# A graph network kernel on one core: the first projection with the column of ones written once, and rows laid out as one, features, score

## The chip, the cores and the metric

One NeuronCore of a Trainium2 chip runs the whole program. The metric is the device time of one execution in microseconds (us), lower is better. The kernel before was executed three times; a further execution was recorded by the hardware profiler.

## The reference

Two attention layers over one graph with 6250 nodes, 256 features in 4 heads of 64, and 206250 edges, with a state space scan and a feed-forward part between them. What matters here is how the first layer begins:

```python
h = jnp.maximum(_layernorm(x, axis=-1), 0.0)
...
proj = (x @ gat_w.T).reshape(n, NH, FOUT)
s_src = jnp.sum(proj * gat_a_src, -1)
s_tgt = jnp.sum(proj * gat_a_tgt, -1)
e = jax.nn.leaky_relu(s_src[src] + s_tgt[tgt], 0.2)
exp_e = jnp.exp(e - jnp.max(e))
denom = jax.ops.segment_sum(exp_e, tgt, num_segments=n)
attn = exp_e / (denom[tgt] + 1e-16)
agg = jax.ops.segment_sum(proj[src] * attn[:, :, None], tgt, num_segments=n)
```

In the second and later lines `x` is the `h` of the first. For each edge the kernel needs, by head, the 64 projected features of the source, a 1 (weighted and summed, it gives `denom`) and the source's score `s_src`.

## The kernel before, in words

The program is a sequence of stages. Each is a block in which the five engines run their own instruction lists; all engines meet at a barrier after each stage, and nothing of the next stage starts before it (`end_phase`, line 96 on).

The stage of the change is the **first projection** (lines 189 to 371). The nodes are padded to 49 tiles of 128, in NG = 7 groups of G = 7 tiles. Per group:

- SyncE loads the group's rows of `x` (`load`, L231), stores the normalised rows `hg` (`store`, L238) and the finished rows `rg` (L240). Load and store buffers `xg`, `hg`, `rg` are double, one half for even groups, one for odd ones. The load for group g+2 is issued once group g has been normalised.
- VectorE computes the statistics of the next group (`norm`, L273 to L285), with one square root by ScalarE between, and then, in `rest`, copies the transposed tiles of this group out of PSUM (L291, `psT` to `hT`); at the group's end it takes a maximum over the scores (L293, `smax`).
- ScalarE normalises the next group's seven tiles (`norm`, L315), and then, in `rest`, takes each projected tile out of PSUM: the four target scores into `tgt` (L322), the row of 264 into `rg` (L323).
- TensorE, in `group`, works one tile ahead: two transposes of tile t (L351), then the projection of tile t-1 into one of two PSUM banks `psR`. The projection is three products that accumulate: first a product of a row of ones with the row `unit` (L361; contraction over one partition, it writes the constant 1 into four columns and zeros elsewhere), then two products with the two halves of the weights `w0` (L363). All are float32, and the profile shows two passes for each float32 product, so six passes per tile, and one for each transpose.

The weights `w0` are put together once, before the loop (L258 to L268), from the transposed weights, four columns for the source scores inside the rows and four for the target scores at the end. A row has ROWG = 4 x 66 columns: per head 64 features, the 1, the score. WID = 65 is the part that is weighted and summed later, ROW = 260 its width over the heads.

What orders the work around the change: TensorE's product for tile u waits until VectorE has copied tile u's transposes (`hT_copied`) and ScalarE has emptied the bank two tiles back (`rows_copied`); its transposes wait for `h_ready` and for `hT_copied` two tiles back. At a group's end VectorE runs the whole `norm` of the group after next before it copies the first transposed tile of the next group.

Later stages read the rows: `scores_start` (L1099) takes the score of each gathered row, `weigh` (L1135) multiplies the first 65 columns of each head by the weight, and `aggregate` (L1683 to L1687) divides the 64 features by the sum of the weights. A later stage has a loop like the first projection's: `project` (`turn` L1880, `product` L1886) makes two float32 transposes of 128 columns and two float32 products of 256 columns per tile, seven tiles at a time, and has no third product.

Of the kernel before, what the change touches and what calls it, by code (L numbers as in the profile page):

```python
# [14 lines left out]
ALU = mybir.AluOpType  # L15
# [73 lines left out]
def dyn(start, size):  # L89
    return bass.DynSlice(start, size)  # L90


def build(nc, io):
    ctx = ExitStack()
    with ctx:
# [27 lines left out]
        def sb(name, shape, dt=F32, c=ctx):  # L123
            return c.enter_context(nc.sbuf_tensor(unique(name), shape, dt))
# [37 lines left out]

        x_v = io["x"].rearrange("(g t p) f -> g p t f", t=G, p=P)
        grp = lambda d: d.rearrange("(g t p) f -> g p t f", t=G, p=P)


        with ExitStack() as c:
# [22 lines left out]
        with ExitStack() as c:  # L190
# [1 line left out]
            gatT = sb("gatT", [P, 2, D], F32, c)  # L192
            gat = sb("gat", [P, 2, D], F32, c)
            ablk = sb("ablk", [P, 2, 2 * H], F32, c)
            w0 = sb("w0", [P, 2, ROWG + H], F32, c)
            unit = sb("unit", [1, ROWG + H], F32, c)
            xg = sb("xg", [P, 2, G, D], F32, c)
            hg = sb("hg", [P, 2, G, D], F32, c)
            hT = sb("hT", [P, G, 2, P], F32, c)
# [18 lines left out]
            with nc.Block() as block:  # L218
# [35 lines left out]
                @block.vector  # L254
                def _(dve):
                    link = Chain(dve, dl)
                    dve.memset(ablk[:, :, :], 0.0).then_inc(ablk_zero, 1)
                    link(dve.memset(w0[:, :, :], 0.0))  # L258
                    link(dve.memset(unit[:, :], 0.0))
                    dve.memset(unit[:, 0:ROWG].rearrange("o (h f) -> o h f", h=H)[:, :, F:F + 1], 1.0).then_inc(w0_ready, 1)  # L260
                    by_head = lambda c: w0[:, c, 0:ROWG].rearrange("p (h f) -> p h f", h=H)
                    dve.wait_ge(w_loaded, ONE + 160)
                    for f in range(2):
                        dve.tensor_copy(by_head(f)[:, :, 0:F], gatT[:, f, :].rearrange("p (h f) -> p h f", h=H)).then_inc(w0_ready, 1)
                    dve.wait_ge(v_ready, ONE + 1)
                    for f in range(2):
                        dve.tensor_copy(by_head(f)[:, :, F + 1], psV[:, f * 2 * H:f * 2 * H + H]).then_inc(w0_ready, 1)
                    dve.tensor_copy(w0[:, :, ROWG:ROWG + H], psV[:, 0:4 * H].rearrange("p (c k) -> p c k", c=2)[:, :, H:2 * H]).then_inc(w0_ready, 1)  # L268

                    def norm(g, p, pair):  # L270
                        dve.wait_ge(x_loaded[p], ONE + pair * 16 + 16)
                        for t in range(G):
                            ins = dve.bn_stats(st[:, t, :], xg[:, p, t, :])  # L273
                        link(ins)
                        dve.sem_inc(stats_passed, 1)
                        for t in range(G):
                            ins = dve.bn_aggr(mv[:, t, :], st[:, t, :])
                        link(ins)
                        dve.wait_ge(sqrt_ready, ONE + g)
                        dve.tensor_scalar(sd[:, :], mv[:, :, 1], EPS, None, ALU.add).then_inc(stat_ready, 1)  # L280
                        dve.wait_ge(sqrt_ready, ONE + g + 1)

                        dve.wait_ge(h_ready, ONE + g * G)
                        link(dve.reciprocal(rstd[:, :], sd[:, :]))
                        dve.scalar_tensor_tensor(nmr[:, :], mv[:, :, 0], -1.0, rstd[:, :], ALU.mult, ALU.mult).then_inc(norm_ready, 1)  # L285

                    def rest(g, p):
                        for t in range(G):

                            dve.wait_ge(hT_done, ONE + g * G + t + 1)  # L290
                            dve.tensor_copy(hT[:, t, :, :], psT[:, t % 2, 0:2, :]).then_inc(hT_copied, 1)  # L291
                        dve.wait_ge(rows_copied, ONE + g * G + G)
                        link(dve.tensor_reduce(smax[:, dyn(g, 1), 0:1], rg[:, p, :, :].rearrange("p t (h f) -> p t h f", h=H)[:, :, :, F + 1], AX.XY, ALU.max))  # L293


                    norm(0, 0, 0)
                    with dve.Fori(0, NG // 2) as pair:
                        link.enter(pair, 8)
                        for p in range(2):
                            norm(pair * 2 + p + 1, 1 - p, pair + p)  # L300
                            rest(pair * 2 + p, p)
                    link.leave(NG // 2)
                    rest(NG - 1, 0)

                @block.scalar
                def _(act):
                    def norm(g, p, pair):
                        act.wait_ge(stat_ready, ONE + g + 1)
                        act.activation(sd[:, :], sd[:, :], ACT.Sqrt).then_inc(sqrt_ready, 1)
                        act.wait_ge(norm_ready, ONE + g + 1)  # L310

                        act.wait_ge(h_stored[p], ONE + pair * 16)

                        for t in range(G):
                            act.activation(hg[:, p, t, :], xg[:, p, t, :], ACT.Relu, bias=nmr[:, t:t + 1],  # L315
                                           scale=rstd[:, t:t + 1]).then_inc(h_ready, 1)

                    def rest(g, p, pair):
                        act.wait_ge(row_stored[p], ONE + pair * 16)
                        for t in range(G):  # L320
                            act.wait_ge(proj_done, ONE + g * G + t + 1)
                            act.copy(tgt[:, dyn(g * G + t, 1), :], psR[:, (p + t) % 2:(p + t) % 2 + 1, ROWG:ROWG + H])  # L322
                            act.copy(rg[:, p, t, :], psR[:, (p + t) % 2, 0:ROWG]).then_inc(rows_copied, 1)  # L323

                    norm(0, 0, 0)
                    with act.Fori(0, NG // 2) as pair:
                        for p in range(2):
                            norm(pair * 2 + p + 1, 1 - p, pair + p)
                            rest(pair * 2 + p, p, pair)
                    rest(NG - 1, 0, NG // 2)  # L330

                @block.tensor
                def _(pe):
# [3 lines left out]
                            ins = pe.matmul(psV[:, i * 2 * H:(i + 1) * 2 * H], gat[:, o, i * P:(i + 1) * P], ablk[:, o, :],  # L337
                                            start=(o == 0), stop=(o == 1))
                    ins.then_inc(v_ready, 1)
                    pe.wait_ge(w0_ready, ONE + 6)  # L340

                    def group(g, p):
                        for t in range(G + 1):
# [9 lines left out]
                            if t >= 1:  # L353
                                u = t - 1
                                pe.wait_ge(hT_copied, ONE + g * G + u + 1)

                                if u >= 1:
                                    pe.wait_ge(rows_copied, ONE + g * G + u - 1)
                                else:
                                    pe.wait_ge(rows_copied, ONE + g * G)  # L360
                                pe.matmul(psR[:, (p + u) % 2, 0:ROWG + H], ones[0:1, :], unit[:, :], start=True, stop=False)  # L361
                                for f in range(2):
                                    ins = pe.matmul(psR[:, (p + u) % 2, 0:ROWG + H], hT[:, u, f, :], w0[:, f, :],  # L363
                                                    start=False, stop=(f == 1))
                                ins.then_inc(proj_done, 1)

                    with pe.Fori(0, NG // 2) as pair:
# [644 lines left out]
                                 "scored squares_begun squared ring_seen pen_added tgt_added maxed w_ready prod_ready main_done evac_done").split()}  # L1012
        gathered = [sem(f"gathered{u}", start=0) for u in range(4)]

        heads = lambda rows: rows.rearrange("p t (h f) -> p t h f", h=H)

        class Gat:


# [73 lines left out]
            def scores_start(self, dve, j, p, u, quad):  # L1093
# [2 lines left out]
                self.at_least(dve, "w_ready", j - 1)  # L1096
                self.at_least(dve, "maxed", j - 1)
                dve.sem_inc(e["ring_seen"], 1)
                dve.tensor_tensor(score[:, p, :, :], heads(ring[:, u, :, :])[:, :, :, F + 1], pen_tbl[:, dyn(j, 1), :].rearrange("p a t -> p (a t)")  # L1099
                                  .unsqueeze(2).to_broadcast([P, KT, H]), ALU.add).then_inc(e["pen_added"], 1)  # L1100

            def scores_add(self, dve, j, p):
# [29 lines left out]
            def weigh(self, dve, j, u, a=0, b=KT):  # L1132
                dve.wait_ge(e["w_ready"], ONE + j + 1)
                self.at_least(dve, "main_done", j - 3)
                ins = dve.tensor_tensor(heads(wrow[:, u, a:b, :]), heads(ring[:, u, a:b, :])[:, :, :, 0:WID],  # L1135
                                        self.psW[:, a * H:b * H].rearrange("p (t h) -> p t h", h=H).unsqueeze(3)
                                        .to_broadcast([P, b - a, H, WID]), ALU.mult)
                if b == KT:
# [427 lines left out]
        with ExitStack() as c:  # L1566
# [38 lines left out]
            with nc.Block() as block:  # L1605
# [49 lines left out]
                def _(dve):  # L1655
# [23 lines left out]
                    def aggregate(g, p):  # L1679

                        ag, h = acc[:, dyn(g * G, G), :], hl[:, p, :, :]
                        dve.tensor_scalar(rst7[:, :], rank[:, dyn(g * G, G)], 0, None, ALU.add).then_inc(m["stage_p"], 1)  # L1682
                        link(dve.tensor_scalar(den[:, :, :], heads(ag)[:, :, :, F], guard[:, 0:1], None, ALU.add))  # L1683
                        link(dve.reciprocal(den[:, :, :], den[:, :, :]))
                        link(dve.tensor_tensor(h.rearrange("p t (h f) -> p t h f", h=H),
                                               heads(ag)[:, :, :, 0:F],
                                               den[:, :, :].unsqueeze(3).to_broadcast([P, G, H, F]), ALU.mult))  # L1687
                        dve.wait_ge(m["h0_got"], ONE + g * 16 + 16)
                        link(dve.tensor_tensor(h, h, h0g[:, :, :], ALU.add))
# [478 lines left out]
```

## Time and profile before

| what | value |
|---|---|
| three executions, median | 6461.47 us (6458.0 to 6466.37) |
| profiled execution, its own time | 6460.89 us |
| profiled execution, span of the trace | 6459.1 us |
| TensorE busy | 4486.5 us, 69% of the span |
| VectorE / ScalarE / GpSimd busy | 60% / 41% / 55% |
| first projection, first product to last | 38.6 to 244.9 us |

The busy shares are means over stages with different limits. The page's slices are 161 us long, so the stage of the change covers the first slice and half of the second. A row of the timeline gives the start in us, the duration in us (of all the instructions merged into it), engine, line, operation and tiles, the number of instructions, and in brackets the engine's idle time before it with what ended it.

### The profile page before, as it was taken

How to read it: one execution, taken by the hardware profiler on the slowest of the kernel's cores; microseconds unless marked ns; L12 is line 12 of the kernel's file. 1: busy time of each engine (PE TensorE's matmuls, PEld its weight loads, DVE VectorE, ACT ScalarE, POOL GpSimd, SP SyncE). 2: the span in 40 equal slices, each digit the busy share in tenths (PEclk: the TensorE clock that was granted, in tenths of full speed). 3: DMA queues.
4: the chain of work that ended last, by engine and by line, in shares of the span. 5: the costliest groups of instructions: out<-in, count | busy, mean ns of one | idle time of the engine just before them, and what ended most of it. 6: DMA issues, size and time to landing. Idle time of an engine off the chain costs nothing. (4 is left out here: it accounts for less than half of the span.)

```text
span 6459.1 us, 102794 instructions
## 1 busy us (share of the span) xinstructions
PE 4486.5 (69%) x20673; PEld 2789.2 (43%) x20674; DVE 3873.3 (60%) x9327; ACT 2654.6 (41%) x6604; POOL 3535.0 (55%) x3652
## 2 busy tenths in 40 slices
PE   6691066688788888888886466647777777777774
PEld 3371022444444444444454355534444444444442
DVE  2398667688888888888885577543333333333334
ACT  2106745677777777777774355500000000000000
POOL 0000200777777777777774111057777777777774
PEclk9955578899999999999998788866666566666665
DMA  2101123444444444444434211133333333333334
GB/s 84 59 0 64 54 91 108 127 119 120 119 120 120 119 120 120 120 120 120 119 109 136 60 46 40 40 112 106 106 106 107 107 107 107 106 106 106 107 107 142
DMA packets 299566, 644.08 MB, mean 100 GB/s; under 512 B 69222, under 2 KB 180083, under 8 KB 299379
## 3 DMA queue, kind: packets, MB, share of 16 engines
q0 software_dynamic: 175168, 489.84, 27.7%
q1 hardware_dynamic: 124339, 153.61, 7.3%
q8 instruction: 19, 0.31, 0.0%
q14 instruction: 40, 0.33, 0.0%
HBM read 565.79 MB, written 77.40 MB: 100 GB/s over the span
## 5 line engine op out<-in xcount | busy, mean ns | idle before, releaser
L1038 POOL DMA_INDIRECT ring<-row_d,idx_stage x1812 | 1762.8, 973 | 889.3 <-issue 497.2
L2016 POOL DMA_INDIRECT ring<-row_d,idx_stage x1712 | 1619.1, 946 | 682.2 <-issue 510.8
L2065 PE MATMUL psAcc<-ring,sel 128*128 128x260 f32 x3424 | 1569.9, 607 | 603.0 <-issue 277.2
L2065 PEld LDWEIGHTS psAcc<-ring,sel 128*128 128x128 f32 x3424 | 904.7, 291 | 1267.6 <-issue 725.6
L2051 DVE TENSOR_TENSOR acc<-acc,psAcc 128x260 f32 x856 | 364.1, 425 | 1375.6 <-PE psAcc L2065 1374.5
L1148 PE MATMUL psAcc<-wrow,sel 128*128 128x260 f32 x3616 | 1003.9, 400 | 0.1
L2022 ACT COPY idx_stage<-src_tbl 128x2 uint32 (+1 forms) x856 | 163.8, 192 | 1986.5 <-PE psAcc L2065 1960.9
L1148 PEld LDWEIGHTS psAcc<-wrow,sel 128*128 128x128 f32 x3616 | 628.8, 191 | 233.8 <-DVE wrow L1135 144.0
L1135 DVE TENSOR_TENSOR wrow<-ring,psW 128x780 f32<-128x780 f32 (+2 forms) x900 | 620.0, 689 | 0.0
L1356 PE MATMUL psY<-hc,ident 128*128 128x448 f32 x896 | 459.7, 595 | 225.7 <-DVE hc L1301 225.5
L1048 ACT ACTIVATE square<-iota_b,dst_tbl 128x128 bf16<-128x128 bf16 x1820 | 580.8, 392 | 0.0
L1069 ACT COPY selT<-psS 128x512 bf16<-128x512 bf16 x454 | 265.6, 585 | 592.3 <-PE psS L1062 585.3
L2039 DVE TENSOR_SCALAR sel<-iota,dst_tbl 128x128 f32<-128x128 f32 x1720 | 464.3, 321 | 0.0
L1647 POOL DMA_INDIRECT ha<-yo_d,rst x49 | 81.0, 1654 | 477.8 <-DVE rst L1682 465.0
L1062 PE MATMUL psS<-ident_b,selb 128*128 128x128 bf16 x1816 | 175.2, 218 | 230.4 <-DVE score L1105 209.1
L1099 DVE TENSOR_TENSOR score<-ring,pen_tbl 128x16 f32<-128x16 f32 x453 | 82.1, 181 | 402.3 <-ACT psW L1128 253.9
L1087 PE MATMUL psS<-tgt,selT 128*128 x5448 | 295.3, 167 | 5.1 <-ACT selT L1069 5.1
L1254 ACT ACTIVATE d_a<-ld_dt,a_neg 128x448 f32<-128x448 f32 x448 | 294.0, 656 | 4.7 <-issue 2.2
L1053 ACT ACTIVATE selb<-square 128x512 bf16<-128x512 bf16 x455 | 286.6, 630 | 14.7
L1087 PEld LDWEIGHTS psS<-tgt,selT 128*128 128x128 bf16 x5448 | 230.5, 96 | 140.4 <-issue 111.1
L1062 PEld LDWEIGHTS psS<-ident_b,selb 128*128 128x128 bf16 x1816 | 111.1, 96 | 394.3 <-issue 367.5
L1075 ACT CAST sel<-selb 128x512 f32<-128x512 bf16 x452 | 280.8, 621 | 0.0
(336 smaller groups left out, 6119.6 us busy)
## 6 DMA issues: line engine op xcount, KB each, us to landing
ring<-row_d,idx_stage POOLq DMA_INDIRECT x3524, 2.8
xg<-in_x SPq DMA_DIRECT2D x14, 896.0 KB, 6.1
row_d<-rg SPq DMA_DIRECT2D x7, 924.0 KB, 5.0
row_d<-acc SPq DMA_DIRECT2D x7, 910.0 KB, 6.8
h_d<-hg SPq DMA_DIRECT2D x7, 896.0 KB, 8.4
keys<-key_d SPq DMA_DIRECT2D x1, 6272.0 KB, 18.4
xs<-hs_d SPq DMA_DIRECT2D x14, 448.0 KB, 5.0
sz_d<-sz SPq DMA_DIRECT2D x14, 448.0 KB, 5.4
```

The costliest lines, as they stand in the source:

```text
L1038: pool.indirect_dma_start(ring[:, u, t, :], None, row0_d, bass.IndirectOffsetOnAxis(idx_stage[:, u, t:t + 1], 0)).then_inc(gathered[u], 16)
L1048: ins = act.activation(square[:, u % 2, t, :], iota_b[:, :], ACT.Square, bias=dst_tbl[:, dyn(j, 1), t], scale=-1.0)
L1053: act.activation(selb[:, u, :, :], square[:, u % 2, :, :], ACT.Relu, bias=1.0, scale=-1.0).then_inc(e["selb_ready"], 1)
L1087: ins = pe.matmul(self.psSt[:, t * H:(t + 1) * H], selT[:, p, t, :], tgt3[:, dyn(tile, 1), q, :].rearrange("p a h -> p (a h)"), start=(q = ...
L1135: ins = dve.tensor_tensor(heads(wrow[:, u, a:b, :]), heads(ring[:, u, a:b, :])[:, :, :, 0:WID], self.psW[:, a * H:b * H].rearrange("p (t h ...
L1148: ins = pe.matmul(self.psAcc[:, u % 2, 0:ROW], sel32[:, u % 2, t, :], wrow[:, u, t, :], start=(t == 0), stop=(t == KT - 1))
L1254: act.activation(d_a[:, u % 2, :], ld["dt"][:, par, u % 2, :], ACT.Exp, scale=a_neg[:, u % 2, dyn(s2 * 2 + u // 2, 1)]).then_inc(m["da_rea ...
L1356: pe.matmul(psY[:, u % 2, 0:T], ident[:, :], hc[:, u % 2, :], start=False, stop=False, skip_group_check=True).then_inc(m["hc_free"], 1)
L2016: pool.indirect_dma_start(ring1[:, u, t, :], None, row1_d, bass.IndirectOffsetOnAxis(idx1[:, u, t:t + 1], 0)).then_inc(gathered1[u], 16)
L2039: ins = dve.tensor_scalar(sel1[:, p, t, :], iota[:, :], dst_tbl1[:, dyn(j, 1), t], None, ALU.is_equal)
L2051: dve.tensor_tensor(to, to, psAcc[:, u % 4, 0:ROW], ALU.add).then_inc(m["evac1_done"], 1)
L2065: ins = pe.matmul(psAcc[:, p, 0:ROW], sel1[:, p, t, :], ring1[:, u, t, :], start=(t == 0), stop=(t == KT1 - 1))
```

## The change

The row of a gathered node becomes one, features, score by head, where it was features, one, score. The ones are no longer computed: VectorE sets them by memset once in both halves of `rg`, the product with `unit` is gone and so is `unit`, `w0` has 264 columns where it had 268, and ScalarE copies 4 x 65 columns from PSUM into a row of 4 x 66, leaving the first column of each head alone. `aggregate` reads the sum of weights from column 0 and the features from 1 to 64. The score stays in column 65 of each head, and the rows keep their size. (`heads`, renamed `in_heads`, moves up.)

```diff
-            w0 = sb("w0", [P, 2, ROWG + H], F32, c)
-            unit = sb("unit", [1, ROWG + H], F32, c)
+            w0 = sb("w0", [P, 2, ROW + H], F32, c)
...
                     dve.memset(ablk[:, :, :], 0.0).then_inc(ablk_zero, 1)
-                    link(dve.memset(w0[:, :, :], 0.0))
-                    link(dve.memset(unit[:, :], 0.0))
-                    dve.memset(unit[:, 0:ROWG].rearrange("o (h f) -> o h f", h=H)[:, :, F:F + 1], 1.0).then_inc(w0_ready, 1)
-                    by_head = lambda c: w0[:, c, 0:ROWG].rearrange("p (h f) -> p h f", h=H)
+                    by_head = lambda c: w0[:, c, 0:ROW].rearrange("p (h f) -> p h f", h=H)
+                    for p in range(2):
+                        dve.memset(in_heads(rg[:, p, :, :])[:, :, :, 0], 1.0).then_inc(w0_ready, 1)
...
-                        dve.tensor_copy(by_head(f)[:, :, F + 1], psV[:, f * 2 * H:f * 2 * H + H]).then_inc(w0_ready, 1)
-                    dve.tensor_copy(w0[:, :, ROWG:ROWG + H], psV[:, 0:4 * H].rearrange("p (c k) -> p c k", c=2)[:, :, H:2 * H]).then_inc(w0_ready, 1)
+                        dve.tensor_copy(by_head(f)[:, :, F], psV[:, f * 2 * H:f * 2 * H + H]).then_inc(w0_ready, 1)
+                    dve.tensor_copy(w0[:, :, ROW:ROW + H], psV[:, 0:4 * H].rearrange("p (c k) -> p c k", c=2)[:, :, H:2 * H]).then_inc(w0_ready, 1)
...
-                            act.copy(tgt[:, dyn(g * G + t, 1), :], psR[:, (p + t) % 2:(p + t) % 2 + 1, ROWG:ROWG + H])
-                            act.copy(rg[:, p, t, :], psR[:, (p + t) % 2, 0:ROWG]).then_inc(rows_copied, 1)
+                            act.copy(tgt[:, dyn(g * G + t, 1), :], psR[:, (p + t) % 2:(p + t) % 2 + 1, ROW:ROW + H])
+                            act.copy(rg[:, p, t, :].rearrange("p (h f) -> p h f", h=H)[:, :, 1:F + 2],
+                                     psR[:, (p + t) % 2, 0:ROW].rearrange("p (h f) -> p h f", h=H)).then_inc(rows_copied, 1)
...
-                    pe.wait_ge(w0_ready, ONE + 6)
+                    pe.wait_ge(w0_ready, ONE + 7)
...
-                                pe.matmul(psR[:, (p + u) % 2, 0:ROWG + H], ones[0:1, :], unit[:, :], start=True, stop=False)
                                 for f in range(2):
-                                    ins = pe.matmul(psR[:, (p + u) % 2, 0:ROWG + H], hT[:, u, f, :], w0[:, f, :],
-                                                    start=False, stop=(f == 1))
+                                    ins = pe.matmul(psR[:, (p + u) % 2, 0:ROW + H], hT[:, u, f, :], w0[:, f, :],
+                                                    start=(f == 0), stop=(f == 1))
...
-                        link(dve.tensor_scalar(den[:, :, :], heads(ag)[:, :, :, F], guard[:, 0:1], None, ALU.add))
+                        link(dve.tensor_scalar(den[:, :, :], in_heads(ag)[:, :, :, 0], guard[:, 0:1], None, ALU.add))
...
-                                               heads(ag)[:, :, :, 0:F],
+                                               in_heads(ag)[:, :, :, 1:WID],
```

On TensorE, at the head of the first projection's loop, the list of before begins like this (`psT` is the bank of the transposes, `hg` the normalised rows, `psR` the bank of the projection, `w` is `w0`):

```order
L349 REGISTER_ALU
L351 MATMUL psT<-ident,hg 128x128 x2
L345 REGISTER_ALU
L351 MATMUL psT<-ident,hg 128x128 x2
L361 MATMUL psR<-unit,ones 128x268
L363 MATMUL psR<-w,hT 128x268 x2
```

The list of the changed kernel at the same place:

```order
L349 REGISTER_ALU
L351 MATMUL psT<-ident,hg 128x128 x2
L345 REGISTER_ALU
L351 MATMUL psT<-ident,hg 128x128 x2
L362 MATMUL psR<-w,hT 128x264 x2
```

The product of `unit` is gone and the other two are four columns narrower; this repeats for all seven tiles of a group, and nothing else of the loop moves.

On VectorE, where the weights are set up ahead of the loop, the list of before:

```order
L257 MEMSET ablk 128x16
L258 MEMSET w 128x536
L259 MEMSET unit 1x268
L260 MEMSET unit 1x4
L264 COPY w<-gatT 128x4x64 x2
L267 COPY w<-psV 128x4 x2
L268 COPY w<-psV 128x2x4
```

and of the changed kernel:

```order
L257 MEMSET ablk 128x16
L260 MEMSET rg 128x28 x2
L263 COPY w<-gatT 128x4x64 x2
L266 COPY w<-psV 128x4 x2
L267 COPY w<-psV 128x2x4
```

Two small memsets of `rg` stand where three memsets stood, in the place ahead of the same copies.

## Rows read from the trace of the kernel before

**Rows 1.** The page: busy tenths of TensorE in 40 slices.
```profile
PE   6691066688788888888886466647777777777774
```
**Rows 2.** Windows: from:to, length, busy by engine, PEclk, DMA share, GB/s.
```profile
34.00:246.00 212.00, 182.03 (x392) 104.06 (x392) 42.06 (x158) 47.56 (x153) 0.00 (x0) 1.00 0.25 79
```
**Rows 3.** Timeline of one tile inside a group, all engines.
```profile
45.81 0.16 ACT L322 COPY tgt<-psR 128x4 f32 x1 [3.26 <-PE psR L363]
45.87 0.39 ACT L323 COPY rg<-psR 128x264 f32<-128x264 f32 x1
...
46.02 1.26 PE L361 MATMUL psR<-unit,ones 1*128 1x268 f32 x2
46.13 0.42 DVE L291 COPY hT<-psT 128x256 f32<-128x256 f32 x1 [3.27 <-PE psT L351]
47.21 1.40 PEld L363 LDWEIGHTS psR<-w,hT 128*128 128x128 f32 x4 [0.69 <-issue]
47.21 2.16 PE L363 MATMUL psR<-w,hT 128*128 128x268 f32 x4
...
49.72 1.26 PE L361 MATMUL psR<-unit,ones 1*128 1x268 f32 x2
```
**Rows 4.** Timeline of the boundary between the first group and the second.
```profile
63.53 1.06 PE L351 MATMUL psT<-ident,hg 128*128 128x128 f32 x4
...
64.81 2.39 DVE L273 BATCH_NORM_STATS2 st<-xg 128x6 f32<-128x256 f32 x7
...
69.03 3.55 ACT L315 ACTIVATE hg<-xg,nmr,rstd 128x256 f32<-128x256 f32 x7 [0.66 <-DVE nmr L285]
...
69.31 1.26 PE L361 MATMUL psR<-unit,ones 1*128 1x268 f32 x2 [4.72 <-DVE hT L291]
```
**Rows 5.** Timeline: first and last product of the seventh group, start of the next stage.
```profile
219.76 1.25 PE L361 MATMUL psR<-unit,ones 1*128 1x268 f32 x2 [0.74 <-DVE hT L291]
...
242.72 2.15 PE L363 MATMUL psR<-w,hT 128*128 128x268 f32 x4
...
252.54 1.77 SPq L412 DMA_DIRECT2D ends<-in_dst  x2
```
**Rows 6.** Timeline of TensorE in the later loop `project`: two of its seven groups.
```profile
3719.01 2.07 PE L1886 MATMUL psM<-w,tT 128*128 128x256 f32 x4 [2.27 <-ACT tT L1804]
...
3727.92 0.49 PE L1880 MATMUL psT<-ident,ha 128*128 128x128 f32 x3
...
4195.68 2.07 PE L1886 MATMUL psM<-w,tT 128*128 128x256 f32 x4 [2.02 <-ACT tT L1804]
...
4197.97 1.91 PE L1886 MATMUL psM<-w,tT 128*128 128x256 f32 x4
...
4200.10 1.11 PE L1886 MATMUL psM<-w,tT 128*128 128x256 f32 x4
...
4201.27 1.03 PE L1886 MATMUL psM<-w,tT 128*128 128x256 f32 x4
...
4203.44 1.89 PE L1886 MATMUL psM<-w,tT 128*128 128x256 f32 x8
```
**Rows 7.** Windows of the second of these groups, columns as in rows 2.
```profile
4195.70:4200.20 4.50, 4.50 (x13) 3.54 (x14) 0.00 (x0) 1.22 (x4) 0.00 (x0) 0.50 0.01 4
4200.20:4205.20 5.00, 5.00 (x27) 4.12 (x26) 0.00 (x0) 2.77 (x9) 0.00 (x0) 0.99 0.00 0
```
**Rows 8.** Window in the second layer's gathering, columns as in rows 2.
```profile
5499.00:5512.00 13.00, 10.11 (x20) 5.88 (x20) 4.92 (x17) 1.15 (x6) 9.73 (x11) 0.54 0.39 102
```
**Rows 9.** DMA issues from 30 to 250 us: count, size, median us to landing.
```profile
row_d<-rg SPq DMA_DIRECT2D x7, 924.0 KB, 5.0
h_d<-hg SPq DMA_DIRECT2D x7, 896.0 KB, 8.4
xg<-in_x SPq DMA_DIRECT2D x5, 896.0 KB, 7.6
```
**Rows 10.** Timeline: TensorE's first product in the set-up ahead of the loop.
```profile
26.02 1.87 PE L337 MATMUL psV<-ablk,gat 128*128 128x8 f32 x8 [26.02 <-DMA ablk<-in_a_tgt]
```

More of the change, by code:

```diff
@@ L164, in build @@
         grp = lambda d: d.rearrange("(g t p) f -> g p t f", t=G, p=P)
+        in_heads = lambda rows: rows.rearrange("p t (h f) -> p t h f", h=H)
         with ExitStack() as c:
@@ L292, in rest @@
                         dve.wait_ge(rows_copied, ONE + g * G + G)
-                        link(dve.tensor_reduce(smax[:, dyn(g, 1), 0:1], rg[:, p, :, :].rearrange("p t (h f) -> p t h f", h=H)[:, :, :, F + 1], AX.XY, ALU.max))
+                        link(dve.tensor_reduce(smax[:, dyn(g, 1), 0:1], in_heads(rg[:, p, :, :])[:, :, :, F + 1], AX.XY, ALU.max))
                     norm(0, 0, 0)
@@ L1013, in build @@
         gathered = [sem(f"gathered{u}", start=0) for u in range(4)]
-        heads = lambda rows: rows.rearrange("p t (h f) -> p t h f", h=H)
         class Gat:
@@ L1098, in scores_start @@
                 dve.sem_inc(e["ring_seen"], 1)
-                dve.tensor_tensor(score[:, p, :, :], heads(ring[:, u, :, :])[:, :, :, F + 1], pen_tbl[:, dyn(j, 1), :].rearrange("p a t -> p (a t)")
+                dve.tensor_tensor(score[:, p, :, :], in_heads(ring[:, u, :, :])[:, :, :, F + 1], pen_tbl[:, dyn(j, 1), :].rearrange("p a t -> p (a t)")
                                   .unsqueeze(2).to_broadcast([P, KT, H]), ALU.add).then_inc(e["pen_added"], 1)
@@ L1134, in weigh @@
                 self.at_least(dve, "main_done", j - 3)
-                ins = dve.tensor_tensor(heads(wrow[:, u, a:b, :]), heads(ring[:, u, a:b, :])[:, :, :, 0:WID],
+                ins = dve.tensor_tensor(in_heads(wrow[:, u, a:b, :]), in_heads(ring[:, u, a:b, :])[:, :, :, 0:WID],
                                         self.psW[:, a * H:b * H].rearrange("p (t h) -> p t h", h=H).unsqueeze(3)
```

## Prediction

> **What bounds the kernel now.** I read the page first, for which slices the stage of the change covers: the first and half of the second, where TensorE is 6 tenths busy or less [rows 1], because those slices also hold the set-up and the stage behind. So next the windows: from 34 to 246 us TensorE is busy 182 of 212 us, VectorE 42 and ScalarE 48, and DMA moves 79 GB/s [rows 2]. TensorE is the only candidate, and the timeline shows how. Inside a group one tile takes 3.70 us, from one product of `unit` at 46.02 to the next at 49.72, and TensorE is never left waiting for another engine: VectorE's copy takes 0.42 us and ScalarE's 0.39 us, both done long before they are needed [rows 3]. Between groups TensorE does wait: its four transposes start at 63.53, and the next product only at 69.31, released by VectorE's copy of `hT`, which stands behind the statistics of the group after next [rows 4]. The stage ends with a barrier, the next one starting at 252.54, some 8 us after the last product [rows 5]. So the time is a sum: seven groups of TensorE's work, six boundaries, a head and a tail. What one group loses the program loses, since nothing of the next stage runs ahead of the barrier.
>
> **A clock that is not what its row says.** The profile gives this stage a granted clock of 1.00 [rows 2]. The durations contradict it. In the loop `project` four passes of 256 columns take 1.91 us where 0.50 is granted [rows 6, 7] and 1.03 us where 0.99 is [rows 6, 7]. The four passes of 268 columns here take 2.16 us [rows 3]; 1.91 x 268/256 is 2.00, 1.03 x 268/256 is 1.08. The whole stage runs at the lower level, 1.2 GHz; I take the 1.00 for a stretch in which no change of the clock was on record.
> The Trainium skill, "TensorE: Matmul & The Clock Gate", Part 1, says that the low clock is the default and that activity releases it; by that too the profile's row would be wrong, as the pass durations say, and if the row were right the outcome would be the slow rival below.
>
> **The change, part by part.**
> *The product of `unit`.* It is gone 49 times. From its start to the start of the next product is 47.21 - 46.02 = 1.19 us [rows 3], more than two passes, since the weight load of the product behind it comes 0.69 us after the one before [rows 3]. That alone is 49 x 1.19 = 58.3 us. Four columns fewer in four passes give 4/268 x 2.16 [rows 3] = 0.03 us per tile, some 1.5 us in all. If nothing else moved, the gain would be 59.8 us.
>
> *The rhythm behind it.* With the product gone, the loop is two transposes and two full products per tile, which is exactly what `project` does. There TensorE goes from transposes to products without a gap: 4200.10 - 4197.97 = 2.13 us per tile at the low level [rows 6]. Scaled for 264 columns (the products alone grow, by 3%) that is 2.19 us per tile, 1.51 us less than the 3.70 of now. The gaps that go with `unit` go too.
>
> *The clock.* This is the largest term. In `project` the clock is at 0.50 for 4.5 us from the first product and at 0.99 from then on [rows 7]; the tiles then take (4203.44 - 4201.27)/2 = 1.085 us [rows 6]. What TensorE did before the rise was this same sequence, transposes and full products without a gap. In the first projection it never rises in 25 us of work per group, though the engine is busy all the time; a third of its passes there use one row of the array, and each tile has gaps. I take it that the loop without `unit` behaves like `project`, because it is the nearest row in every respect: same engine, same operations, same group of seven tiles, preceded by the same kind of wait. One group of `project` takes 4203.44 + 1.89 - 4195.68 = 9.65 us, the other 3727.92 - 3719.01 = 8.91, plus 0.2 for its last end, 9.1 [rows 6]; their mean, 9.4, scaled by 264/256 is 9.65 us. A group of now takes 242.72 + 2.15 - 219.76 = 25.11 us [rows 5]. Gain 15.46 us for each of the first six groups, 92.8 us. The boundaries leave TensorE idle for some 5 us, and after 2.0 to 2.3 us of such waiting `project` starts at the low level [rows 6, 7], so each group pays its slow beginning anew. Only the last boundary is short (0.74 us of idle, [rows 5]), so the seventh group should run at the high level throughout: 7 x 1.085 x 1.03 less two pairs of transposes plus the last end, about 7.6 us, a gain of 17.5 us. Sum of both: 110.3 us.
>
> *What is late next.* At 1.1 us per tile VectorE (0.42) and ScalarE (0.39, and 0.16 for the four scores) still fit [rows 3]. ScalarE is busy with L315 until 72.58, 3.3 us after the group's first product [rows 4], and then empties bank 0 by 3.9; TensorE wants that bank back for its third product at about 3.7 to 4.5. At most 0.2 us per group, and I count nothing. The group period falls from 25.1 + 5.8 = 30.9 to some 15.4 us. In it SyncE's queue moves three transfers, of 5.0, 8.4 and 7.6 us to landing [rows 9], which overlap; at a boundary the load is issued a full group ahead of the statistics that need it. I count nothing, with its own rival below. The boundary keeps its chain: last row copy, maximum, statistics, square root, copy of `hT`, all on VectorE and ScalarE.
>
> *The memsets and copies.* The memsets of the set-up lie beside DMAs for which TensorE waits until 26.02 [rows 10], the old ones and the new. Without that cover the two new ones, 28 columns each, would cost less than two copies of 256 columns, 0.84 us [rows 3]. The row copy now goes head by head, 4 x 65 for 264 in one run: between a hair less than now (four columns fewer) and, if each head paid a start of its own, 3 times the 0.16 us of the copy of four columns more [rows 3], hidden inside a group, and exposed once at each boundary: 0 to 3.4 us for seven. I take 0.5. Reading column 0 and 1 to 64 in `aggregate` has the same shapes as before, 0. The other stages read rows of the same size from the same columns of score.
>
> Profiled execution 6460.9 - 110.3 + 0.5 = 6351.1 us. It lies 0.6 us below the median of 6461.47, less than the three runs differ, so I predict 6351 us.
>
> **The rivals.**
> *The clock stays low.* For it: it never rose in this stage, and in the second layer's gathering TensorE is busy 10.1 of 13 us with full products and mostly stays low, 0.54 [rows 8]. Against it: there each tile's four products stand in gaps, in `project` and now here they do not. Then a tile takes 2.19 and the gain is 49 x 1.51 = 74 us: 6387. If the gaps stay as well, 59.8: 6401.
> The Trainium skill, same page, Part 4, says that transposes on TensorE do not count as busy for the clock; by that rule the two transposes per tile would thin the work and this rival would gain. Two of the six passes in `project` are transposes too, and there the clock rises in both groups [rows 6, 7], so the trace does not bear it out as a reason here.
>
> *A transfer becomes the bound.* If the three transfers of a boundary ran one after the other, 21 us [rows 9], a group could not be shorter than that: 5 x (21 - 15.4) = 28 us given back, 6379. Against it: the DMA engines' share is 0.25 over the stage [rows 2], and half the period makes it 0.5.
>
> *Slower.* Suppose the row with 1.00 is right and the stage runs at 2.4 GHz now. With a third of the passes gone the clock could fall to half. Low-level tiles would then take twice 2.19 us, 4.38, against 3.70: 49 x 0.68 = 33 us lost, 6494. It decides as soon as a tile takes more than 3.70 us. For it stands one column of the profile, against it the durations of equal passes.
>
> *No change.* Only if the trace's stages were not in series; the barrier excludes it. 1%.
>
> **How the numbers follow.** Clock rises as in `project`: 81%, 6351, its own range 6338 to 6364 (0.9 us more or less in each of seven groups, from the two groups of `project` being 0.55 apart and the rise coming earlier or later, the row copy's 3.4 us, and the 4 us by which runs differ). Low clock: 11%, 6387 to 6401. Transfers: 5%, about 6379. Slower: 2%. No change: 1%. The range, 6338 to 6390, holds the first case, the transfers and the nearer end of the low clock. This kernel's measurement tells 0.2%, 13 us, from no change; all cases but the last two are faster by more.
>
> **What would show it.** In the trace of the changed kernel: 98 one-row records gone; tiles of about 2.2 us at the start of a group and about 1.1 us at its end; the products right behind the transposes, without idle time before their weight loads; groups of 9 to 10 us, the last under 8; boundaries still near 6 us with VectorE's statistics in them; the next stage starting near 142 us. A tile of 2.2 us throughout speaks for the low clock, of 2.5 for gaps that stay; a wait of VectorE's statistics on `xg` for the transfers. The forecast is wrong if the stage's end does not move by 95 to 125 us, or if a later stage gives some of it back.

## The result, and the profile after

| | before | changed |
|---|---|---|
| median of the runs | 6459.74 us (6452.68 to 6466.37, 4 runs) | 6346.54 us (6345.43 to 6357.27, 4 runs) |
| ratio, 95% interval | | 0.9829 (0.9818 to 0.9841) |
| profiled execution, span | 6459.1 us | 6344.2 us |
| start of the stage behind | 252.54 us | 142.10 us |

The changed kernel is 1.7% faster, 113 us, where 110 were forecast (6351 predicted, 6346.5 measured). By the trace 110.4 of them lie in the first projection. The page's first line of slices answers to rows 1: the stage and its set-up now end inside the first slice.

```profile
PE   4640375888888888888884666467777777777774
PEclk8555687999999999999997888766666666666665
```

The timeline of the first group, TensorE's products with ScalarE's row copy and VectorE's `hT` copy, answers to rows 3 and 5:

```profile
38.52 2.13 PE L362 MATMUL psR<-w,hT 128*128 128x264 f32 x4 [2.99 <-DVE hT L290]
...
40.44 0.64 PE L351 MATMUL psT<-ident,hg 128*128 128x128 f32 x2
...
40.86 1.97 PE L362 MATMUL psR<-w,hT 128*128 128x264 f32 x4
...
43.05 1.58 PE L362 MATMUL psR<-w,hT 128*128 128x264 f32 x4
...
44.69 1.06 PE L362 MATMUL psR<-w,hT 128*128 128x264 f32 x4
...
45.80 1.06 PE L362 MATMUL psR<-w,hT 128*128 128x264 f32 x4
...
45.93 0.38 ACT L322 COPY rg<-psR 128x260 f32<-128x260 f32 x1
46.00 0.42 DVE L290 COPY hT<-psT 128x256 f32<-128x256 f32 x1 [0.69 <-PE psT L351]
```

Two tile lengths are in it, as in `project`: 43.05 - 40.86 = 2.19 us, then 45.80 - 44.69 = 1.11 us, where every tile took 3.70 before [rows 3]. There is no idle time ahead of the products.

The boundary to the second group, which answers to rows 4, has kept its chain:

```profile
48.69 0.60 PE L351 MATMUL psT<-ident,hg 128*128 128x128 f32 x4
...
49.92 2.39 DVE L272 BATCH_NORM_STATS2 st<-xg 128x6 f32<-128x256 f32 x7
...
54.14 3.55 ACT L314 ACTIVATE hg<-xg,nmr,rstd 128x256 f32<-128x256 f32 x7 [0.66 <-DVE nmr L284]
...
54.43 2.13 PE L362 MATMUL psR<-w,hT 128*128 128x264 f32 x4 [5.13 <-DVE hT L290]
```

The clock, in windows of the changed kernel (from:to, length, busy time and instructions of PE, PEld, DVE, ACT and POOL, PEclk, DMA share, GB/s):

```profile
38.50:44.10 5.60, 5.58 (x15) 4.34 (x16) 1.14 (x3) 4.02 (x11) 0.00 (x0) 1.00 0.92 265
44.10:49.00 4.90, 4.90 (x28) 4.12 (x27) 1.27 (x3) 1.78 (x9) 0.00 (x0) 1.00 0.20 71
...
54.43:57.80 3.37, 3.37 (x9) 2.65 (x10) 0.70 (x2) 3.37 (x9) 0.00 (x0) 0.51 0.97 309
57.80:63.50 5.70, 5.70 (x32) 4.74 (x31) 1.70 (x4) 2.40 (x11) 0.00 (x0) 1.00 0.33 116
```

The second group runs 3.4 us at 0.51 and the rest at 1.00. The first window says 1.00 too, but 15 passes stand in its 5.6 us and 28 in the 4.9 us of the second: it ran at the low level. The likely reason for the 1.00 is that the record held no change of the clock yet.

### The profile page after: what moved, and what is told of

Its sections match the earlier page's. It is cut to its first block and busy times, and to the rows that moved or that the text cites. A ratio compares the mean times of both kernels' runs of the same rounds, so it can differ in the third digit from the quotient of the medians.

```text
span 6344.2 us, 102597 instructions
## 1 busy us (share of the span) xinstructions
PE 4372.8 (69%) x20575; PEld 2736.9 (43%) x20576; DVE 3870.7 (61%) x9326; ACT 2654.2 (42%) x6604; POOL 3530.2 (56%) x3652
```

## Experiments

Each ratio is against the kernel before, run beside the new one; its medians there were 6460.8, 6461.2 and 6457.1 us, and each ratio below but that of the 64-row kernel comes from repeated executions. "Stage" is the start of the stage behind in the trace, 252.5 us before. The rest of the program, from there to the end, took 6192 to 6215 us in the thirteen traces, so a few us of a total say nothing of the change; the stage is the sharper measure.

**The layout alone.** Change against the changed kernel, in part (the weights go to columns 1 to 64 of each head as there):

```diff
-                    for p in range(2):
-                        dve.memset(in_heads(rg[:, p, :, :])[:, :, :, 0], 1.0).then_inc(w0_ready, 1)
+                    link(dve.memset(w0[:, :, :], 0.0))
+                    link(dve.memset(unit[:, :], 0.0))
+                    dve.memset(unit[:, 0:ROWG].rearrange("o (h f) -> o h f", h=H)[:, :, 0:1], 1.0).then_inc(w0_ready, 1)
...
+                                pe.matmul(psR[:, (p + u) % 2, 0:ROWG + H], ones[0:1, :], unit[:, :], start=True, stop=False)
```

> The new order of the row (one, features, score) with everything else as before: the product of unit is kept, w0 has 268 columns, ScalarE copies 264 in one run, aggregate reads column 0 and columns 1 to 64. Theory (the product's removal is all of the gain, the layout costs and gives nothing): within 0.2% of before, 6460 us, groups of 25.1 us. Rival (the layout itself matters, in aggregate or in the gathering stages): any part of the later 4 us, up to 6455 or 6465.

Measured 6458.1 us, ratio 1.0001 (0.9991 to 1.0011), stage 252.6. The layout gives and costs nothing that can be seen. In the changed kernel the operations of `aggregate` that read it last as long as before, 2.03 us for the features.

**The product's removal alone.** Against the kernel before: `unit` and its product gone, ones by memset in column 64, and

```diff
-                            act.copy(rg[:, p, t, :], psR[:, (p + t) % 2, 0:ROWG]).then_inc(rows_copied, 1)
+                            act.copy(row[:, :, F + 1], got[:, :, F])
+                            act.copy(row[:, :, 0:F], got[:, :, 0:F]).then_inc(rows_copied, 1)
```

> The product's removal without the new order of the row: ones by memset in column 64 of each head, ScalarE copies the scores and the features with one operation each. Theory (ScalarE has room inside a group; only the last tile's extra copy is seen at each boundary): 49 operations of about 0.2 us, six of them exposed, 1 us over the changed kernel, 6348 us. Rival (ScalarE, with 0.16 + 0.2 + 0.39 us per tile plus its 3.6 us of normalising, becomes the bound of a group at the high clock): 1 us per group, 6354.

Measured 6351.9 us, ratio 0.9831 (0.9814 to 0.9847), stage 143.5, which is 1.4 us behind the changed kernel's 142.1. The first forecast was 1 us, the rival 7. The total lies between the two (6348 and 6354), but the stage decides for the first. So the removal is all but 1.4 us of the gain. The new order of the row saves one ScalarE operation per tile, and little of that reaches the end of the stage.

**The same product over 128 rows.** What made the old product special, its length or its single row? Rows 1 to 127 of `unit` are zero, so the result is the same.

```diff
-            unit = sb("unit", [1, ROWG + H], F32, c)
+            unit = sb("unit", [128, ROWG + H], F32, c)
...
-                    dve.memset(unit[:, 0:ROWG].rearrange("o (h f) -> o h f", h=H)[:, :, F:F + 1], 1.0).then_inc(w0_ready, 1)
+                    dve.memset(unit[0:1, 0:ROWG].rearrange("o (h f) -> o h f", h=H)[:, :, F:F + 1], 1.0).then_inc(w0_ready, 1)
...
-                                pe.matmul(psR[:, (p + u) % 2, 0:ROWG + H], ones[0:1, :], unit[:, :], start=True, stop=False)
+                                pe.matmul(psR[:, (p + u) % 2, 0:ROWG + H], ones[0:128, :], unit[:, :], start=True, stop=False)
```

> Before, with the product of unit made over all 128 rows of the array (127 of them zero in unit): same output, same number of passes and columns. Theory (passes over one row are no work in the clock's eyes, and they bring the gaps): the clock rises in each group, tiles of 3.1 us at the low level and 1.56 at the high one, groups of 12 to 13 us, last one 10.7, in all 89 us less than before: 6371 us (6360 to 6385). Rival (the clock stays low, and only the gaps go): tiles of 3.1, 29 us less, 6431. Rival (neither clock nor gaps hang on the rows, it is the third product as such): 6460, tiles of 3.70.

Measured 6377.5 us, ratio 0.9872 (0.9856 to 0.9889), stage 165.6. A kernel with just as many passes and columns as before, and with more rows at work in them, is 83 us faster than before. TensorE's timeline in its second group (from the first `unit` product to the tiles at the high level; PEld is the weight load):

```profile
56.66 1.26 PE L361 MATMUL psR<-unit,ones 128*128 128x268 f32 x2 [5.13 <-DVE hT L291]
57.27 1.67 PEld L363 LDWEIGHTS psR<-w,hT 128*128 128x128 f32 x4
57.71 1.99 PE L363 MATMUL psR<-w,hT 128*128 128x268 f32 x4
59.50 0.63 PE L351 MATMUL psT<-ident,hg 128*128 128x128 f32 x2
59.92 1.10 PE L361 MATMUL psR<-unit,ones 128*128 128x268 f32 x2
60.82 1.83 PE L363 MATMUL psR<-w,hT 128*128 128x268 f32 x4
...
62.70 0.62 PE L361 MATMUL psR<-unit,ones 128*128 128x268 f32 x2
...
64.28 0.62 PE L361 MATMUL psR<-unit,ones 128*128 128x268 f32 x2
```

A high tile takes 64.28 - 62.70 = 1.58 us (1.56 expected); from the transposes at 59.50 to the product at 59.92 there are 0.42 us, the two passes themselves and no gap. The low tile takes 60.82 - 57.71 = 3.11 us (3.1 expected). The weight load shows where a gap went: here the load for the full product starts at 57.27, 0.44 us ahead of the product, while with one row both start together at 47.21, after 0.69 us without a load [rows 3]. The single row cost twice, once as gaps and once as a clock that stayed low.

**Products over 32 and 64 rows.** The edit is the same with 32 and 64.

> Before, with the product of unit made over 32 rows of the array. If the gaps come with any change in the number of rows, tiles stay at 3.70 us at the low level; if only a single row brings them, 3.1. If the clock counts passes whatever their rows as long as a quarter of the array works, it rises and the time comes near that of 128 rows, 6378 to 6395 us; if it goes by the rows, it stays low, 6431 (no gaps) to 6460 (gaps). My guess is 6460, since the product over 128 rows differs from the one-row one in both.

> Before, with the product of unit made over 64 rows. With 128 rows the gaps went and the clock rose (6378), with 32 neither (6463). Theory (the gap comes with every change of the number of rows, and the clock stays low because of it and of the partly empty passes): tiles of 3.70 us, no rise, 6460. Rival (64 rows count for enough): the clock rises in some groups, 6390 to 6440, with the gaps still there.

32 rows: 6463.1 us, ratio 0.9998 (0.9989 to 1.0008), stage 252.6, tiles of 84.17 - 80.47 = 3.70 us. As with one row, to a hundredth:

```profile
80.47 1.26 PE L361 MATMUL psR<-unit,ones 32*128 32x268 f32 x2
...
84.17 1.26 PE L361 MATMUL psR<-unit,ones 32*128 32x268 f32 x2
```

64 rows, one execution each: 6432.7 beside 6452.2, stage 216.2. Its low tiles are at 3.70 us too, so the gaps are all there, but the clock rises in five of the first six groups, between 8 and 20 us after the group's first product (the fourth group stays low to its end), and the seventh starts high. The second group:

```profile
74.32 1.26 PE L361 MATMUL psR<-unit,ones 64*128 64x268 f32 x2
75.51 1.17 PE L363 MATMUL psR<-w,hT 128*128 128x268 f32 x4
...
76.83 0.72 PE L361 MATMUL psR<-unit,ones 64*128 64x268 f32 x2
...
78.80 0.72 PE L361 MATMUL psR<-unit,ones 64*128 64x268 f32 x2
```

My theory (no rise) fell here, and the rival held: with the same sequence in time, the clock rose late or not at all with 64 rows, and never with 32. The gaps stand where the number of rows changes from product to product: they are there for 1, 32 and 64, absent for 128. A single row by itself brings none. In the stage behind, four passes over one row and 403 columns follow each other at the low level:

```profile
151.37 3.05 PE L494 MATMUL psC<-cnt,ones 1*128 1x403 f32 x4 [16.94 <-DVE cnt L436]
```

A low pass of 268 columns takes (2.16 - 1.26)/2 = 0.45 us, and a row of the timeline is 0.36 us longer than its passes [rows 3]; four passes of 403 columns without a gap make 4 x 0.68 + 0.36 = 3.07. And the clock goes with the number of rows at work: of the six groups that start low it rises in all with 128 rows, in five with 64, in none with 32 or 1.

**Gaps without the wide passes.** Two kernels put small products over one row into the changed kernel, one or two per tile:

```diff
+                                pe.matmul(psV[:, 0:8], ones[0:1, :], w0[0:1, 0, 0:8], start=True, stop=True)
                                 for f in range(2):
```

(the second kernel has this line inside the loop, ahead of each product). The bank `psV` is read by nobody here.

> The changed kernel with a product over one row and 8 columns put ahead of each tile's two products, into a bank that nobody reads: it brings back the change of rows and its gaps, but hardly any streaming. Theory (gaps of this size do not keep the clock low, the many idle passes over one row did): the clock rises in each group, tiles about 2.8 us low and 1.5 to 1.7 high, 20 to 27 us over the changed kernel: 6366 to 6374. Rival (the gaps kept it low): 2.8 us throughout, 44 us less than before, 6415.

> The changed kernel with two products over one row and 8 columns per tile, one ahead of each of its two products. From the run with one of them: it adds 0.82 us to a tile at the low level (3.01 for 2.19), so two make about 3.8 us, of which 2.19 are transposes and full products, as in the 3.70 us of before, but without the wide passes over one row. Theory (the clock does not care for the passes over one row, it sees full work thinned by gaps): it never rises, groups of some 25.8 us, 6465 us. Rival (the wide passes over one row are what held it low, gaps only delay the rise): it rises in part of the groups, 6400 to 6430.

One per tile: 6389.3 us, ratio 0.9885 (0.9868 to 0.9902), stage 181.5. Two per tile: 6468.5 us, ratio 1.0014 (1.0004 to 1.0024), stage 258.8. With one the clock rises in every group, in the first and fifth at the usual place (4 and 6 us after the first product) and in the other four later, after 10 to 16 us: in the third group there are three whole low tiles, 3.01 us each, before it.

```profile
81.00 2.13 PE L363 MATMUL psR<-w,hT 128*128 128x264 f32 x4
...
84.01 2.13 PE L363 MATMUL psR<-w,hT 128*128 128x264 f32 x4
...
87.02 2.13 PE L363 MATMUL psR<-w,hT 128*128 128x264 f32 x4
...
90.02 1.65 PE L363 MATMUL psR<-w,hT 128*128 128x264 f32 x4
...
92.13 1.16 PE L363 MATMUL psR<-w,hT 128*128 128x264 f32 x4
...
93.75 1.16 PE L363 MATMUL psR<-w,hT 128*128 128x264 f32 x4
```

My 20 to 27 us for it were too few; it cost 43 in the median, since I had taken the rise at the usual place. Its four executions spread from 6375 to 6397 us, and the traced one is the longest of them. With two, a tile takes 89.35 - 85.53 = 3.82 us and no tile of any group runs high:

```profile
85.53 0.59 PE L362 MATMUL psV<-w,ones 1*128 1x8 f32 x2
...
89.35 0.59 PE L362 MATMUL psV<-w,ones 1*128 1x8 f32 x2
```

That is the picture of before: 2.19 us of transposes and full products in a tile of 3.7 or 3.8, and whether the rest is gaps or wide passes over one row makes no difference. The rival, that only the wide passes held the clock down and that it would rise here (6400 to 6430 us), did not come.

The window of this kernel beside that of the 32-row kernel shows again how the clock's column is to be read:

```profile
70.00:250.00 180.00, 159.18 (x415) 101.71 (x415) 31.77 (x115) 36.56 (x121) 0.00 (x0) 0.50 0.24 77
```

```profile
38.00:244.00 206.00, 179.99 (x387) 103.24 (x388) 38.74 (x142) 43.60 (x143) 0.00 (x0) 1.00 0.26 81
```

Both stretches run at the low level, by their passes. In the first kernel the column changes for the first time between 68 and 70 us, in the first boundary, and says 0.50 from then on; so the clock must have been high for a moment in that boundary, in which no product runs. In the second kernel the column does not change in the stage, and it says 1.00.

**A version that beats both: interleaved lists.** The boundaries were the largest idle piece left, 5.1 to 5.7 us five times, 26.7 us together. VectorE's list now runs, for each group, copy, copy, maximum of the group before, statistics of three tiles, copy, statistics of four, copy, aggregate, copy, scale, copy, copy; ScalarE's takes the next group's normalising between its row copies. For this both lists are written out, where a loop over pairs of groups stood; what that alone does was not measured:

```diff
+                    for g in range(NG):
+                        n = g + 1 < NG
+                        turned(g, 0)
+                        turned(g, 1)
+                        if g:
+                            top(g - 1)
+                        if n:
+                            stats(g + 1, range(0, 3))
+                        turned(g, 2)
+                        if n:
+                            stats(g + 1, range(3, G))
+                        turned(g, 3)
+                        if n:
+                            aggregated(g + 1)
+                        turned(g, 4)
+                        if n:
+                            scaled(g + 1)
+                        turned(g, 5)
+                        turned(g, 6)
+                    top(NG - 1)
```

> The changed kernel with VectorE's and ScalarE's lists written out so that the statistics and the normalising of the next group stand between the tiles of this one, where they stood in one piece at the group's start; the maximum over the scores is taken two tiles into the next group. It aims at the boundaries, some 5.6 us of idle TensorE five times. Theory (the boundary's chain is all that holds TensorE there, and the transfers have room): period 15.4 to 9 or 10 us, TensorE high for most of the stage, 20 to 30 us less than the changed kernel: 6321 (6315 to 6330). Rival (the transfers, 2.7 MB per group, now bound it): period 11 to 13 us, 6330 to 6340, with VectorE's statistics waiting for xg.

Measured 6304.8 us (6299.1 to 6313.5), ratio 0.9765 (0.9748 to 0.9781), stage 107.1: 42 us less than the changed kernel in the median and 35.0 in the stage, where I had expected 20 to 30. The other 7 us lie behind the stage, and the comparison on one chip below has 8 us there as well (44 in the median, 36 in the stage); where they come from is open. A window over its whole stage, and the first products of two neighbouring groups:

```profile
36.00:99.00 63.00, 58.83 (x290) 46.74 (x289) 39.67 (x155) 42.29 (x147) 0.00 (x0) 1.00 0.83 266
```

```profile
46.79 1.13 PE L392 MATMUL psR<-w,hT 128*128 128x264 f32 x4 [0.58 <-DVE hT L290]
...
55.78 1.13 PE L392 MATMUL psR<-w,hT 128*128 128x264 f32 x4 [0.57 <-DVE hT L290]
```

The period is 9.0 us for 15.5. I had counted the boundary's idle time and forgotten that without it the clock does not fall, so the slow beginning of each group goes as well: groups two to six took 9.5 us on average where an all-high one takes 7.6, some 10 us in all. Both together are 36 us; the first product also starts 2.9 us earlier (35.60 for 38.52), and some 4 us of idle time stay. The transfers now fill 0.83 of the DMA engines' time at 266 GB/s, and VectorE waited for `xg` once, 0.3 us.

> The interleaved kernel with TensorE one tile ahead across groups too: the next group's first transposes stand ahead of this group's last product, its loop written out for all 49 tiles. In the interleaved kernel a group takes 9.0 us, 7.8 of them work at the high clock; the idle piece behind the first transposes is 0.6 us, another 0.4 us stands at the fourth tile. Theory (the piece at the group's start goes): 6 x 0.6 to 0.9 us less, 6300 us. Rival (ScalarE or the transfers hold the period at 9 us): no difference, 6305.

> The changed kernel as it is, for a comparison on one chip with the interleaved one: 6346 us, the stage behind starting at 142 us.

In the first of these TensorE makes the transposes of the next group's first tile ahead of this group's last product: 6306.7 us, ratio 0.9765 (0.9752 to 0.9779), stage 105.2; the changed kernel on the same chip 6351.0 us, ratio 0.9832 (0.9819 to 0.9845), stage 141.4. Its stage is 1.9 us shorter than the interleaved kernel's, and the time is the same. The idle time ahead of a group's first product is gone. What the fourth tile loses has grown from 0.3 to 0.7 us: its copy of `hT` stands behind VectorE's statistics of four tiles, which start at 64.82 and last to 66.22. The period is 8.8 us for 9.0:

```profile
64.82 1.40 DVE L272 BATCH_NORM_STATS2 st<-xg 128x6 f32<-128x256 f32 x4
...
66.73 1.16 PE L385 MATMUL psR<-w,hT 128*128 128x264 f32 x4 [0.40 <-DVE hT L290]
```

**Interleaved, with `unit` kept.** The lists of the interleaved kernel in the kernel of the first experiment.

> The interleaved lists of VectorE and ScalarE, but with the product of unit in it. It tells whether the two gains add up. Theory (boundaries go, the clock stays low since the tile is as before): five boundaries of 5.6 us become about 1.3, 22 us less than before, 6438 us, so that both changes together give more than their sum (114 + 22 = 136, measured 156), the difference being the slow start of each group that vanishes only where the clock can be high. Rival (without idle boundaries the clock rises here too): under 6400.

Measured 6369.7 us (6354.1 to 6382.9), ratio 0.9853 (0.9833 to 0.9874), stage 165.4. I had written 6438, with "under 6400" for the rival, and the rival held. The trace shows the moment, at the end of the second group:

```profile
84.70 2.16 PE L394 MATMUL psR<-w,hT 128*128 128x268 f32 x4
86.65 1.06 PE L382 MATMUL psT<-ident,hg 128*128 128x128 f32 x4
87.80 0.71 PE L392 MATMUL psR<-unit,ones 1*128 1x268 f32 x2
...
89.77 0.71 PE L392 MATMUL psR<-unit,ones 1*128 1x268 f32 x2
...
91.73 0.71 PE L392 MATMUL psR<-unit,ones 1*128 1x268 f32 x2
```

Between two groups four full passes and four transposes now stand together, 84.70 to 87.7, and there the clock rises; the end of the first group, with its transposes at 60.59, had passed without it. The trace doesn't show what made the second one differ, and with executions 29 us apart the rise may well come at another place in each. From then on it stays up to the end of the stage, in tiles of 91.73 - 89.77 = 1.96 us with the same one-row product that never let it rise inside a group. Work that did not bring the clock up in 50 us was enough, once it was up, to keep it there. The gains of the two changes are not independent: 91 us for the lists alone, 113 for the product alone, 156 for both.

## Why the prediction was right

Step by step, by its own numbers:

- *TensorE bounds the stage, and the program is a sum of stages.* Held. The stage behind starts 252.54 - 142.10 = 110.4 us earlier; the sum of the steps was 110.3. That the two agree to 0.1 us is luck, since the start moved by 111.1 us in the repeated run. The other 4.5 us of the span come from later stages. No run ties them to the change: behind the stage the two traces of the changed kernel took 6202.1 and 6208.3 us, on both sides of the 6206.6 of before, and the layout alone measured 1.0001.
- *The clock stands at the low level in spite of a row of 1.00.* Held, and now seen within one kernel: the first two windows of the changed kernel both say 1.00, one with passes of the low length and one with passes of the high one.
- *The rhythm without `unit` is that of `project`.* Held: 2.19 us forecast and measured for the low tile, 1.11 for the high one.
- *The clock rises in each group and falls in each long boundary.* Held. From first product to last end the six groups take 10.34, 9.23, 10.07, 9.11, 10.06 and 9.09 us, mean 9.65, which is the forecast value; the rise comes after some 5.0 to 5.6 us in the odd groups and after 3.1 to 3.4 us in the even ones. The forecast took its mean from two groups of `project` that happened to lie apart in the same way, 9.65 and 9.1 us; nothing in the prediction said that the groups here would alternate, so the hit to a hundredth is luck as well.
- *The seventh group runs high throughout.* Held: its last product group stands here, the first at 126.83, so 133.60 + 0.83 - 126.83 = 7.6 us, as forecast.

```profile
126.83 0.94 PE L362 MATMUL psR<-w,hT 128*128 128x264 f32 x3 [1.15 <-DVE hT L290]
...
133.60 0.83 PE L362 MATMUL psR<-w,hT 128*128 128x264 f32 x3
```

- *ScalarE and the transfers have room.* Held: ScalarE waits for TensorE before its row copies, and no statistics wait for `xg`. The strided copy takes 0.38 us where the straight one took 0.39 [rows 3]; my 0.5 us for it was not needed.
- *The rule on transposes.* The Trainium skill, "TensorE: Matmul & The Clock Gate", Part 4, says of the transpose mode that it does not count as busy the same way; if transposes did not count at all, each tile here would have shown the clock only its 1.76 us of products in 2.19. Here the trace does not agree. Behind the stage, TensorE does nothing but transposes (line 508), after 20 us of idle time; its timeline in the changed kernel:

```profile
176.78 1.12 PE L508 MATMUL psC<-ident,srcf 128*128 128x128 f32 x4 [20.22 <-DVE dstf L475]
...
179.05 1.11 PE L508 MATMUL psC<-ident,srcf 128*128 128x128 f32 x4 [0.30 <-DVE src_tbl L480]
179.97 0.96 PE L508 MATMUL psC<-ident,dstf 128*128 128x128 f32 x4
181.32 0.66 PE L508 MATMUL psC<-ident,srcf 128*128 128x128 f32 x4 [0.39 <-DVE src_tbl L480]
```

Four of them take 1.12 us at first and 0.66 from 181.32 on: the clock rose on transposes alone. It does not always do so. In six of the thirteen traces it rises after some 4 us of them; in the other seven, that of before among them, the same transposes stay low for 8 us or more. So transposes can lift the clock, and whether they count in full is not shown.

Where the reasoning was weaker than the number: the prediction gave two reasons for the low clock, gaps and one-row passes, and did not separate them. The runs say more. The third product as such does not hold the clock down: with 128 rows it stayed and the clock rose. The gaps of a 3.70 us tile do not always hold it down: with 64 rows it rose in five of six groups. The wide passes over one row are not needed to hold it down: with two 8-column products they were gone and it never rose. Gaps and passes over few rows thin the full work alike, and that thinning is the reading that fits all these runs while the clock is low. It is a reading and not shown, since no run changed idle time alone.

## What to carry to other kernels

A product over one row to write a constant is not a cheap product: it takes its columns' full time, brings a gap before and behind it when its neighbours use all rows, and in the loop of before the clock stayed low around it, so here 1.19 us per tile on paper were 2.25 in the run (110.4/49). Check a clock column against the length of equal passes before believing it, above all ahead of the first recorded change. When TensorE idles at a regular boundary, count the slow passes after it as part of the boundary's price: closing five gaps, 27 us on paper, and some 3 us at the start brought the end of the stage forward by 35.

## What the runs showed of the hardware

- A product over 1, 32 or 64 rows between products over 128 rows costs some 0.6 us more than its passes at the low level: tiles of 3.70 us against 3.11 with 128 rows. At the high level it is 1.96 against 1.58. The weight load of the product behind it does not start while it runs. Four one-row passes in a row have no such gaps (3.05 us for 403 columns each). An 8-column product with one row costs 0.82 us per tile at the low level (3.01 for 2.19) and 93.75 - 92.13 - 1.11 = 0.51 at the high one.
- The clock is not symmetric. The same tile with a one-row product kept it low for 50 us and then, once lifted by a denser moment, ran at the high level for the remaining 70 us.
- Transposes alone lifted the clock after some 4 us in six traces, and did not within 8 us in seven.
- The windows at the start of these traces show 1.00 at either level, up to the first recorded change of the clock.
